# A decoder layer with a state-space scan: one accumulating transfer moved within the last batch, one product and its mix moved in the tail

## What was changed

`SKIP_AT` gets a value for each batch: in the last one u times D is added ahead of tile 26's sum instead of tile 29's. The expert product of batch 2 goes to the bank of `last_ps["up"][0]` and directly behind that batch's down product, so ahead of the gated transposes. Its mix on VectorE goes ahead of the copy of the second half of x2T, and the first up product of the last batch waits for that mix. The idle products write another bank, and their numbers change.

```diff
-WARM = (2, 1, 2)
+WARM = (4, 2)
...
-SKIP_AT = 4
+SKIP_AT = (4, 4, 4, 1)
...
-    return sums_of(b - 1) + m + (1 if m > SKIP_AT else 0)
+    return sums_of(b - 1) + m + (1 if m > SKIP_AT[b] else 0)
...
+        def expert_ps(b):
+            return last_ps["up"][0] if b == LB - 1 else t_ps
...
             def expert_out(b):
-                pe.wait_ge(t_free, t_unit(b, "expert"))
+                if b < LB - 1:
+                    pe.wait_ge(t_free, t_unit(b, "expert"))
+                o = expert_ps(b)
                 for a in range(2):
                     for k in range(KT):
-                        m = pe.matmul(t_ps[:, a * HID:(a + 1) * HID], x2T[:, k, a * P:(a + 1) * P], exp_w[:, k, :],
+                        m = pe.matmul(o[:, a * HID:(a + 1) * HID], x2T[:, k, a * P:(a + 1) * P], exp_w[:, k, :],
...
-                    pe.matmul(last_ps["up"][0], wqkv_hi[:, 0, 0:P], wqkv_hi[:, 1, 0:512], start=True, stop=True)
+                    pe.matmul(w_ps, wqkv_hi[:, 0, 0:P], wqkv_hi[:, 1, 0:512], start=True, stop=True)
...
             down(LB - 1)
-            idle_products(WARM[0])
+            expert_out(LB - 1)
             pe.wait_ge(proj_added, B)
             for j in range(2):
                 pe.wait_ge(last_gated, j + 1)
...
-            expert_out(LB - 1)
-            idle_products(WARM[1])
+            idle_products(WARM[0])
             for a in range(2):
                 pe.wait_ge(x2_ready, 2 * LB + a + 1)
...
-            idle_products(WARM[2])
+            idle_products(WARM[1])
             for a in range(2):
                 pe.wait_ge(last_x2T[a], 1)
+                if a == 0:
+                    pe.wait_ge(t_free, t_unit(LB - 1, "expert") + 1)
...
-                    m = dve.scalar_tensor_tensor(out=res3[:, t, :], in0=t_ps[:, a * HID:(a + 1) * HID],
+                    m = dve.scalar_tensor_tensor(out=res3[:, t, :], in0=expert_ps(b)[:, a * HID:(a + 1) * HID],
...
+            mix_expert(LB - 1)
             dve.wait_ge(last_full["x2T1"], 1)
             dve.tensor_copy(x2T[:, :, P:2 * P], last_ps["x2T"][1][:, 0:2 * P].rearrange(
                 "p (k s) -> p k s", k=KT)).then_inc(last_x2T[1], 1)
-            mix_expert(LB - 1)
...
-                if m == SKIP_AT + 1:
+                if m == SKIP_AT[b] + 1:
```

## The computation

```python
x = _layernorm(x + _L0_attn_ref(x, weight_qkv, weight_proj))
x = _layernorm(x + _L0_xattn_ref(ctx_1024, x, ...))
x = _layernorm(x + _L0_ffn_ref(x, W_up, W_down, W_gate, W_expert))

# in _L0_xattn_ref: u is the convolved, activated context (256 channels, 16 states each)
    def step(state, inp):
        d, b, c, u = inp
        dA = jnp.exp(d[..., None] * A)
        state = state * dA + (d * u)[..., None] * b[:, None, :]
        y = jnp.einsum('bdn,bn->bd', state, c)
        return (state, y)
    ...
    y = y + D[None, :, None] * x          # x is u here
    y = y * silu(z)

# in _L0_ffn_ref
    shared_out = relu(x @ W_up.T) @ W_down.T
    expert_out = x @ W_expert
    return shared_out + rw.sum(-1) * expert_out   # rw: softmax of the top two gate logits
```

## Baseline

| | |
|---|---|
| time, median of 3 runs | 306.75 us (306.65 to 306.93) |
| profiled execution: time, span | 309.43 us, 307.6 us |
| mean granted TensorE clock of the profiled execution | 0.976 |
| TensorE matmul busy | 284.1 us (92%) |
| VectorE busy | 261.7 us (85%) |
| ScalarE busy | 223.5 us (73%) |
| GpSimd busy | 156.5 us (51%) |
| accumulating transfers y_sb<-wqkv_f | x27, 512 KB, median 5.4 us |
| accumulating transfers y_sb<-u | x4, 256 KB, median 4.0 us |

### Profiler output for the unedited kernel

The page is one execution under the profiler, slowest core; times in us unless marked ns, Lnnn a source line. Parts: engine busy times, 40 slices in busy tenths (PEclk is TensorE's granted clock), DMA queues, the critical chain, the costliest instruction groups (busy, mean ns, idle before and its releaser), DMA issues. The chain is left out here.

```text
span 307.6 us, 5411 instructions
## 1 busy us (share of the span) xinstructions
PE 284.1 (92%) x1871; PEld 242.5 (79%) x1871; DVE 261.7 (85%) x328; ACT 223.5 (73%) x640; POOL 156.5 (51%) x184
## 2 busy tenths in 40 slices
PE   3995999999997999999999998999999999799494
PEld 3653868879896988889888987898889888698283
DVE  0396399969999998996999999995989999996666
ACT  2449789687886699587768869797877897857224
POOL 2581609891934992937162755574583613722100
PEclk9999699999999999999999999999999999999779
DMA  7999300198373827385767546756747264447002
GB/s 221 336 357 289 132 0 11 63 235 209 77 194 70 210 43 211 65 185 104 194 136 167 139 113 136 200 102 149 168 145 192 36 176 108 91 74 153 17 2 68
DMA packets 18954, 42.89 MB, mean 139 GB/s; under 512 B 3304, under 2 KB 9968, under 8 KB 18928
## 3 DMA queue, kind: packets, MB, share of 16 engines
q0 software_dynamic: 5264, 15.73, 28.3%
q1 hardware_dynamic: 13664, 26.82, 26.9%
HBM read 25.64 MB, written 1.18 MB: 87 GB/s over the span
## 5 line engine op out<-in xcount | busy, mean ns | idle before, releaser
L1435 POOL TENSOR_SCALAR e_sb<-e_sb,rsum 128x128 f32<-128x128 f32 x120 | 106.1, 1198 | 18.2 <-DVE rsum L1047 18.2
L1075 DVE TENSOR_TENSOR_SCAN wqkv_f<-decay,wqkv_f 128x1024 f32<-128x1024 f32 x32 | 79.1, 2472 | 1.4 <-ACT decay L795 0.4
L1424 POOL DMA_DIRECT2D y_sb<-wqkv_f x27 | 24.0, 890 | 77.2 <-DMA y_sb<-wqkv_f 39.5
L482 PE MATMUL proj_ps<-wp_f,o_sb 128*128 128x256 f32 x240 | 56.9, 380 | 0.0
L795 ACT ACTIVATE decay<-dt,a_mat 128x255 f32<-128x255 f32 x128 | 54.0, 499 | 0.8 <-DVE dt L1236 0.8
L482 PEld LDWEIGHTS proj_ps<-wp_f,o_sb 128*128 128x128 f32 x240 | 43.3, 190 | 5.5 <-issue 0.8
L1043 DVE TENSOR_REDUCE negmax<-s_ps 128x2 f32<-128x512 f32 (+1 forms) x48 | 31.4, 682 | 15.0 <-PE s_ps L434 12.5
L367 PE MATMUL w_ps<-xT_hi,wqkv_hi 128*128 128x256 f16 x150 | 41.0, 273 | 1.8 <-ACT q_sb L743 1.7
L1067 DVE TENSOR_TENSOR wqkv_f<-du,b_row 128x1024 f32<-128x1024 f32 x32 | 41.2, 1287 | 0.0
L368 PE MATMUL w_ps<-xT_lo,wqkv_hi 128*128 128x256 f16 x150 | 40.9, 273 | 0.0
L369 PE MATMUL w_ps<-xT_hi,wqkv_lo 128*128 128x256 f16 x150 | 40.9, 273 | 0.0
(11 more groups left out here) (216 smaller groups left out, 541.6 us busy)
## 6 DMA issues: line engine op xcount, KB each, us to landing
y_sb<-wqkv_f POOLq DMA_DIRECT2D x27, 512.0 KB, 5.4
b_row<-bc_rows SPq DMA_DIRECT2D x16, 512.0 KB, 5.0
c_row<-bc_rows SPq DMA_DIRECT2D x16, 512.0 KB, 4.4
wp_f<-in_wpT SPq DMA_DIRECT2D x1, 2048.0 KB, 13.8
wqkv_f<-in_wqkvT SPq DMA_DIRECT2D x1, 1536.0 KB, 8.3
resid<-in_x SPq DMA_DIRECT2D x1, 1024.0 KB, 5.4
y_sb<-u POOLq DMA_DIRECT2D x4, 256.0 KB, 4.0
wqkv_f<-in_wqkvT SPq DMA_DIRECT2D x1, 768.0 KB, 7.4
```

Source lines behind the costliest of these rows:

```text
L482: m = pe.matmul(proj_ps[:, a * HID:(a + 1) * HID], o_sb[:, h, a * P:(a + 1) * P], wp_f[:, g * QPG + h, :], start=g == h == a == 0, stop=g ...
L1075: dve.tensor_tensor_scan(h_st[:, t % RING, :], decay[:, t % RING, :], drive[:, t % 2, :], 0.0, ALU.mult, ALU.add).then_inc(scan_done, 1)
L1435: pool.tensor_scalar(e, e, rsum[:, i % 2, 2 * h + n:2 * h + n + 1], 1.0, ALU.mult, ALU.mult).then_inc(e_scaled, 1)
```

## Expected

It took the last batch's tail to be bounded by GpSimd's serial chain of sums into y_sb, then VectorE's fold; 0.6 us lost and 0.85 gained made it about 0.3 us faster, 306.5 us, range 305.4 to 307.6.

## Timing with the edit

The edit cost 0.86% of the run time.

The changed kernel takes 309.44 us (308.4 to 310.41, 6 runs) against 306.91 us (306.65 to 308.79, 6 runs) for the kernel before: ratio 1.0086, interval 1.0052 to 1.012. It is about 2.5 us slower, outside the predicted range of 305.4 to 307.6.

The account below looks back on a forecast made before the run.

Parts of the forecast that it names:

- the chain of sums is only reordered, and the row scaling behind it comes later: GpSimd's sums into y_sb: the 4.1 us link moves behind tile 25, row scaling 4.1 us later, chain end unchanged.
- The shift of the last projection by 4.1 us, and a loss of 0.4 us by it: TensorE's last projection ends near 288.3 instead of 284.22; VectorE adds it at 287.88 now, so about 0.4 us lost.
- 0.2 us more because the expert product now stands ahead of the gated transposes: Batch 2's expert product ahead of the gated transposes on TensorE raises the loss from 0.4 to about 0.6 us.
- The earlier start of the first up product by 0.7 us: Tail: VectorE's mix frees the bank at about 295.9, so the up product starts then instead of 296.63, 0.7 us gained.
- 0.1 to 0.2 more because TensorE stays busy and so at the higher clock: Tail on TensorE: staying busy keeps the higher clock, a further gain of 0.1 to 0.2 us.
- the sum had it 0.85 shorter: Total of the tail's gains in the prediction: 0.85 us gained, set against 0.6 lost.
- The 3.62 us of the expert product in its old place: Expert product at the lower clock, ahead of the x2T transposes until 295.33, though its first operand was ready near 294.3.
- The strongest way to the other side: Delayed rows push exponentials, last scans and last projection over 4.1 us, past VectorE's idle time before the fold: about 307.8 us.

## Afterwards

### Why the prediction was wrong

It forecast 306.5 us, slightly faster; the changed kernel took 309.44 against 306.91. The main cause is TensorE's clock: both parts of the change leave TensorE idle and put dependent work right behind. Filling both idle stretches with products that nobody reads took the changed kernel from 308.43 to 305.97 us in one comparison (306.67 for the kernel before there), which is more than the 1.76 us that the change had lost. How the loss divides between the two stretches rests on the traces, one or two executions of each kernel.

- **That the chain of sums is only reordered, and the row scaling behind it comes later: right in kind.** Adding u times D ahead of tile 26's sum pushed the scaling of the next-to-last group from 1.99 us (260.51 - 258.52) to 5.65 us (263.03 - 257.38) after the last group's first score product, so 3.66 us later where 4.1 was forecast. The end of the chain did not stay where it was: the last sum was issued 2.2 us sooner, and VectorE's fold of y_sb no longer waited for it. That gained nothing, since VectorE then waited 0.92 us for the last projection. TensorE waited 3.99 us for the rows instead of 0.66. With those rows scaled ahead of GpSimd's wait for tile 26's sum, the time up to the second residual of the last batch (res2, which VectorE adds up behind the gated transposes) fell by 2.65 us.
- **The shift of the last projection by 4.1 us, and a loss of 0.4 us by it: mis-sized, for one term was missing.** The projection behind the wait ran at the lower clock (3.36 us instead of 1.89, granted 0.58), so the last one started 4.87 us later (28.59 against 23.72 us after the first score product). Before, it had ended at 284.22 and VectorE, which had waited for the last sum until 285.81, took it up at 287.88: 3.66 us of room. 4.87 less 3.66 is 1.2 us, and the stretch up to the second residual grew by 1.17 us. With 18 idle products in the wait (and 12 in the tail), the projection took 1.89 us and that stretch was 32.87 us, below the 33.23 of before.
- **0.2 us more because the expert product now stands ahead of the gated transposes: not seen.** From VectorE's addition of the last projection to the second residual it took 3.72 us (291.78 - 288.06) against 3.87 (291.75 - 287.88).
- **The earlier start of the first up product by 0.7 us: right.** From the second residual it came after 4.15 us (295.93 - 291.78) instead of 4.88 (296.63 - 291.75).
- **"0.1 to 0.2 more because TensorE stays busy and so at the higher clock": this step failed, and by most.** The expert product had kept TensorE busy for 3.62 us between the gated transposes and the x2T transposes. In its new place it runs earlier, and the four idle products left there last 1.03 us; TensorE then waits 1.62 us for VectorE. So it does not stay busy. The granted clock fell to 0.51 just as the up products began, and from the first of them to the gate logits it took 3.48 us (299.41 - 295.93) instead of 1.88 (298.51 - 296.63). Against 0.7 gained, 1.6 are lost: the stretch behind the second residual grew by 0.88 us, where the sum had it 0.85 shorter. With 12 idle products instead of 4, the up products took 1.13 and 1.06 us and the stretch 12.57 us instead of 14.20.
- **The 3.62 us of the expert product in its old place: read rightly as a time at the lower clock, but kept as its price whatever the other half of the change did.** With the addition moved alone, TensorE came to it after 0.97 us of waiting instead of 3.47 and 0.72, and it took 1.89 us; the stretch behind the second residual was 12.32 us, the shortest seen, against 12.57 for the new order with 12 idle products. The order that the change replaces was slow because of an idle time ahead of it, which the other half of the change mostly removes, so the 0.7 us were no gain over the old order at full clock.
- **The strongest way to the other side, late rows shifting the last projection by more than the room that VectorE has for it, 307.8 us: it happened, by 1.2 us**, but that is under half of the loss. The addition moved alone measured 1.0025 (0.9985 to 1.0065) of the kernel before.

Together the two halves cost 2.05 us from the last group's first score product to the last normalization in the traces, 1.17 by the late rows and 0.88 behind the second residual. What remains to the 2.5 us measured is not assigned; executions differ by more than that ahead of the last group.

The Trainium skill, "TensorE: Matmul & The Clock Gate", section "Part 1: The HAM clock gate", says that a gate halves the array's clock from 2.4 to 1.2 GHz after an idle time and restores it after sustained work. The traces agree in both directions: 0.51 to 0.58 behind the idle stretches, 1.00 again in the 3.6 us behind the slow up products, and no fall there when the stretches were filled.

### What to carry to other kernels

When a product moves away from a place where it waited, price the work behind it at both clocks: what looked like a blocker may be what kept TensorE busy. A wait of TensorE can cost its length and then again in the products that follow it, when the granted clock falls behind it; here it was 3.3 us more of waiting and 1.5 us more of projection. Before lengthening a chain of waits in one engine's list, look at what else stands behind those waits; here, eight row scalings that another engine needed stood behind a wait for a transfer, and putting them ahead of it shortened the time from the last group's first score product to the second residual by 2.65 us.

### What the runs showed of the hardware that was not expected

In the changed kernel the granted clock did not fall during the idle time but after it: it was still 1.00 through the 4.0 us in which TensorE waited for the rows, and low (0.58 on average) only in the 3.8 us behind them. In the tail it stayed at 1.00 through the wait and the transposes behind it, and fell to 0.51 with the up products. A busy stretch thus pays for an idle one that lies ahead of it. This is not so everywhere: in the kernel before, the clock fell within the wait of 3.47 us that ends at 289.85 (granted 1.00 from 288.4 to 289.0 and 0.50 from 289.5 to 289.8).

GpSimd's eight row scalings took 6.30 us while VectorE was busy, and 3.91 us while VectorE waited for most of the time (4.35 us busy in the 8 us from 262 of the changed kernel, 7.94 in the same window of the kernel before). The sum of tile 28, which stands behind the scalings in GpSimd's list, was then issued 5.06 us after that of tile 27 instead of 6.84, and that is 1.8 of the 2.2 us by which the last sum was issued sooner after the first score product (20.56 against 22.74 us). That VectorE is busy does not settle it alone: with the rows scaled ahead of the wait, the eight took 4.50 us while VectorE was busy for 4.44 of 4.60 us. What differs as well is how long VectorE ran instructions with two inputs in SBUF (the product L1067 and the scan L1075, by their lines in the kernel before) beside them: 3.7 us beside the 6.30, 2.3 beside the 4.50 and 0.9 beside the 3.91. The Trainium skill, "GPSIMD Engine Reference", section "8. Key points", says that GpSimd shares its SBUF interfaces with VectorE and that some VectorE instructions, those with two SBUF inputs among them, contend with it; the order of the three durations agrees with that, though no run here isolates it.
